# Masks and value bias of a sparse attention layer: from VectorE to ScalarE and TensorE

### What does this kernel compute?

```python
xn = layernorm(x)
x = x + causal_attention(xn) + top2_of_8_experts(xn)        # layer 0
xn = layernorm(x)
q, k, v = xn @ Wq.T + bq, xn @ Wk.T + bk, xn @ Wv.T + bv    # layer 1, 16 heads of 8
key_scores = xn @ Wks + bks
top_k_idx = top_k(where(causal, key_scores, -inf), 64)      # per query
top_k_idx = minimum(top_k_idx, position)
probs = softmax(q . k[top_k_idx] / sqrt(8))
x = x + (probs . v[top_k_idx]) @ Wo.T + bo + fp4_ffn(xn)
```

### What was edited?

The masks of the second layer are written by ScalarE: `Relu(1e30 * (rank - 63.5))` with scale and bias of the activation, positive where a key is masked and zero elsewhere; the matmul that adds a mask to the scores takes the negative identity for the identity. The value bias is added in PSUM by a matmul of a row of ones with the bias row, after each value matmul, and ScalarE copies the values out. The constants table gets the negative identity, the biases of the activations and a float32 table of ones.

```diff
+        "negative": -np.eye(P),
-        "slot_limit": (TOPK - 0.5 - (i % TOPK))[:, None],
+        "over_limit": np.full((P, 1), MASKED * (TOPK - 0.5)),
+        "over_slot_limit": MASKED * (TOPK - 0.5 - (i % TOPK))[:, None],
+        "ones32": np.ones((P, P)),
...
             def values_in1(b):
-                    last = nc.tensor.matmul(s0[:, blk(t)], xext[:, t, 0:P], wv1[:, :], start=True, stop=True)
+                    nc.tensor.matmul(s0[:, blk(t)], xext[:, t, 0:P], wv1[:, :], start=True, stop=False)
+                    last = nc.tensor.matmul(s0[:, blk(t)], cf("ones32")[0:1, :], bv1[0:1, :], start=False, stop=True)
...
             def gathered_in(b):
-                    last = nc.tensor.matmul(s0[:, 512 + P * t:640 + P * t], xgd[:, t].rearrange("p a r -> p (a r)"),
-                                            wv1[:, :], start=True, stop=True)
+                    nc.tensor.matmul(s0[:, 512 + P * t:640 + P * t], xgd[:, t].rearrange("p a r -> p (a r)"),
+                                     wv1[:, :], start=True, stop=False)
+                    last = nc.tensor.matmul(s0[:, 512 + P * t:640 + P * t], cf("ones32")[0:1, :], bv1[0:1, :],
+                                            start=False, stop=True)
...
-                    nc.tensor.matmul(part, cb("ident"),
+                    nc.tensor.matmul(part, cb("negative"),
...
```

On VectorE `values_own`, `values_gathered`, `masks` and `masks_turned` go. On ScalarE, at the same names of the order, come:

```diff
+            def masks(b):
+                act.wait_ge(maskA_psum, at(maskA_psum, b, 1))
+                nc.scalar.activation(mask_qk[:, 0:P + EXT], scores[0][:, 0:P + EXT], ACT.Relu, scale=-MASKED, bias=cf("over_limit"))
+                nc.scalar.activation(mask_qk[:, P + EXT:SLOTS], scores[0][:, 512:512 + 2 * EXT], ACT.Relu, scale=-MASKED,
+                                     bias=cf("over_limit")).then_inc(maskA_ready, 1)
+            def masks_turned(b):
+                act.wait_ge(maskB_psum, at(maskB_psum, b, 1))
+                nc.scalar.activation(mask_kq[:, :, :], scores[0][:, 0:T].rearrange("p (t q) -> p t q", t=NB), ACT.Relu,
+                                     scale=-MASKED, bias=cf("over_limit"))
+                nc.scalar.activation(mask_gq[:, :, :], scores[0][:, 512:896].rearrange("p (t q) -> p t q", t=NB - 1), ACT.Relu,
+                                     scale=-MASKED, bias=cf("over_slot_limit")).then_inc(maskB_ready, 1)
+            def values_own(b):
+                act.wait_ge(v_psum[1], at(v_psum[1], b, 1))
+                copy(vaug[1][:, :, :, 0:D], scores[0][:, 0:512].rearrange("p (t h d) -> p t h d", t=NB, d=D), v_ready[1])
+            def values_gathered(b):
+                act.wait_ge(vg_psum, at(vg_psum, b, 1))
+                for half in range(2):
...
+                    last = nc.scalar.activation(vgath[r, :, half::2, 0:D], vg, ACT.Copy)
+                last.then_inc(vgath_ready, 1)
```

More of the change, by code:

```diff
@@ L990, in exp_tile1 @@
                     mask = (mask_gq[:, t - 1, :] if h0 is None else mask_kq[:, t, :])
-                    nc.tensor.matmul(part, cb("ident"), mask.unsqueeze(1).broadcast_to([P, 4, P]), start=True, stop=False)
+                    nc.tensor.matmul(part, cb("negative"), mask.unsqueeze(1).broadcast_to([P, 4, P]), start=True, stop=False)
                     for k in range(4):
@@ L1382, in picks @@
                 last.then_inc(pick_ready, 1)
[L1384 to L1390, removed]
             def gathered_ahead(b):
@@ L1397, in gathered_ahead @@
                 last.then_inc(aheadg_ready, 1)
[L1399 to L1422, removed]
             def maxima1(b, n):
@@ L1532, in turn @@
                         normalize_tokens(b, 1, x1)
-                    elif name == "values_in1":
-                        values_own(b)
                     elif name == "ahead1":
@@ L1546, in turn @@
                         gathered_ahead(b)
[L1547 to L1551, removed]
                     elif name == "max1":
@@ L1668, in gathered_scores @@
                                      ACT.Identity, bias=bks[:, 0:1]).then_inc(srow_ready, 1)
+            def masks(b):
[15 more added lines that the diff above has]
+                for half in range(2):
+                    r = slice(TOPK * half, TOPK * half + TOPK)
+                    vg = scores[0][r, 512:896].rearrange("p (t h d) -> p t h d", t=NB - 1, d=D)[:, :, half::2, :]
+                    last = nc.scalar.activation(vgath[r, :, half::2, 0:D], vg, ACT.Copy)
+                last.then_inc(vgath_ready, 1)
             def exponentials1(b, n):
@@ L1739, in turn @@
                         gathered_scores(b)
+                    elif name == "gathered1":
+                        values_gathered(b)
+                    elif name == "values_in1":
+                        values_own(b)
+                    elif name == "masks_qk1":
+                        masks(b)
+                    elif name == "masks_kq1":
+                        masks_turned(b)
                     elif name == "turn_maxima1":
```

### Where does the old version spend its time?

The page is one execution under the profiler, slowest core; times in us unless marked ns, Lnnn a source line. Parts: engine busy times, 40 slices in busy tenths (PEclk is TensorE's granted clock), DMA queues, the critical chain, the costliest instruction groups (busy, mean ns, idle before and its releaser), DMA issues.

```text
span 646.1 us, 11602 instructions
## 1 busy us (share of the span) xinstructions
PE 535.4 (83%) x4469; PEld 357.5 (55%) x4469; DVE 454.1 (70%) x1148; ACT 272.2 (42%) x508; POOL 117.7 (18%) x214
## 2 busy tenths in 40 slices
PE   4896797898789899897888898997898895667686
PEld 3685334776556346775556346784565253445454
DVE  3698594689876785689777795788856556687531
ACT  4321484441243586440333785441343781402232
POOL 2610162100200163000200262000200561000200
PEclk9999598999999899999999999999999797867768
DMA  6510103033000104033000103040000000230000
GB/s 190 146 43 18 52 2 97 2 93 99 3 4 2 52 2 116 1 108 85 3 4 1 53 2 114 26 124 29 1 4 3 2 3 16 64 111 3 0 4 16
DMA packets 19830, 27.31 MB, mean 42 GB/s; under 512 B 3008, under 2 KB 18880, under 8 KB 19008
## 3 DMA queue, kind: packets, MB, share of 16 engines
q1 hardware_dynamic: 17664, 25.54, 13.6%
q10 hardware_dynamic: 2112, 1.05, 0.6%
HBM read 18.25 MB, written 7.93 MB: 41 GB/s over the span
## 4 chain that ended last, share of the span: by engine, by line
PE 49%; DVE 28%; ACT 8%; issue 8%; DMA 4%; POOL 1%; SPq 1%; ACTq 0%; DVEq 0%; POOLq 0%
PE gu_ps L773 5%; DVE negm L1430 5%; PE o_ps L858 4%; DVE negm L1353 4%; PE scores L841 4%; PE scores L991 3%; PE y_ps L792 3%; PE scores L974 2%; PE gu_ps L700 2%; PE scores L819 2%; PE scores L979 2%; PE o_ps L1020 2%; DMA qs<-negT 2%; ACT probs L1674 2%; PE scores L995 2%
## 5 line engine op out<-in xcount | busy, mean ns | idle before, releaser
L1818 POOL TENSOR_SCALAR_AFFINE_SELECT probs<-probs 128x128 f32<-128x128 f32 (+2 forms) x176 | 69.2, 399 | 134.2 <-ACT probs L1637 128.9
L1637 ACT ACTIVATE probs<-scores 128x512 f32<-128x512 f32 (+1 forms) x176 | 84.5, 574 | 17.0 <-PE scores L841 16.9
L1674 ACT ACTIVATE probs<-scores 128x1024 f32<-128x1024 f32 x44 | 44.6, 1024 | 78.8 <-PE scores L995 69.6
L1353 DVE TENSOR_REDUCE negm<-scores 128x1 f32<-128x512 f32 (+3 forms) x113 | 69.8, 664 | 9.3 <-PE scores L821 8.6
L1430 DVE TENSOR_REDUCE negm<-scores 128x4 f32<-128x768 f32 (+1 forms) x56 | 54.2, 991 | 16.8 <-PE scores L979 15.9
L773 PE MATMUL gu_ps<-wgu,xnT 128*128 128x256 f32 x224 | 58.7, 388 | 1.2 <-issue 1.2
L1845 POOL TENSOR_TENSOR probs<-probs,const 128x1024 f32<-128x1024 f32 x8 | 18.9, 2385 | 219.6 <-ACT probs L1674 219.6
L841 PE MATMUL scores<-qs,ks 99*128 99x512 bf16 (+3 forms) x256 | 50.8, 328 | 8.6 <-DVE kparts L1278 4.7
L858 PE MATMUL o_ps<-probs,vaug 128*16 128x128 f32 (+3 forms) x512 | 48.3, 474 | 1.7 <-ACT oraw L1593 1.5
L1622 ACT ACTIVATE sg<-gu_ps 128x256 f32<-128x256 f32 x56 | 21.5, 384 | 66.4 <-PE gu_ps L773 63.5
L974 PE MATMUL scores<-mask_qk,constb 128*128 128x384 bf16 (+1 forms) x112 | 43.2, 386 | 3.7 <-DVE negm L1430 3.5
(11 more groups left out here) (226 smaller groups left out, 1064.4 us busy)
## 6 DMA issues: line engine op xcount, KB each, us to landing
dq<-qparts SPq DMA_DIRECT2D x8, 384.0 KB, 2.5
qs<-dq SPq DMA_DIRECT2D x8, 384.0 KB
dk<-kparts SPq DMA_DIRECT2D x4, 528.0 KB, 2.9
ks<-dk SPq DMA_DIRECT2D x4, 528.0 KB
qs<-dq SPq DMA_DIRECT2D x8, 256.0 KB
dk<-kparts SPq DMA_DIRECT2D x4, 384.0 KB, 2.5
ks<-dk SPq DMA_DIRECT2D x4, 384.0 KB
ks<-dk SPq DMA_DIRECT2D x4, 352.0 KB
```

The lines of the kernel that those rows point to most:

```text
L1353: nc.vector.tensor_reduce(negm[0][:, qb, heads[0]:heads[0] + k], src, AX.X, ALU.max, negate=True).then_inc(max_done[0], 1)
L1637: nc.scalar.activation(half_probs(n)[:, 0:w], score_banks[n % 4][:, 0:w], ACT.Exp, scale=SCALE).then_inc(exp_done[0], 1)
L1674: nc.scalar.activation(probs[n % RING][:, :], scores[SCORE_TILES1.index(("exp1", n)) % 2][:, :], ACT.Exp, scale=SCALE).then_inc(exp_done[1 ...
L1818: nc.gpsimd.affine_select(diagonal, diagonal, [[0, len(heads)], [1, P]], ALU.is_ge, 0.0, base=0, channel_multiplier=-1).then_inc(later_zer ...
```

### How fast was the old version?

| | before |
|---|---|
| time, median of 3 runs (lowest to highest) | 647.62 us (640.36 to 649.64) |
| profiled execution: time, span | 647.86 us, 646.1 us |
| mean granted TensorE clock | 0.927 |
| TensorE matmul busy | 535.4 us (83%) |
| VectorE busy | 454.1 us (70%) |
| ScalarE busy | 272.2 us (42%) |
| GpSimd busy | 117.7 us (18%) |
| chain that ended last | TensorE 49%, VectorE 28%, ScalarE 8%, issue 8% |

### What was expected?

TensorE and VectorE were taken to pace each other in the middle turns, VectorE to hold the last. Sum: 2.6 + 3 x 1.0 = 5.6 us, from 647.6 to 642 us, range 633 to 649.

### Faster or slower?

Run time went up by 1.1%.

The change made the kernel slower: a median of 651.69 us (650.93 to 658.26, 4 runs) against 645.59 us (640.36 to 649.64, 4 runs) on the same chip, a ratio of 1.0113 with a 95% interval of 1.0064 to 1.0161. The profiled execution has a span of 650.4 us. Every ratio here leaves out runs in the chip's slower state; there was one, of 649.45 us, among the four of the kernel with the masks alone, whose median still counts it.

What follows compares the result with a forecast made beforehand.

Steps and rivals of the forecast that it cites:

- The price of the bias matmuls: Seven added bias matmuls per batch on TensorE: 0.7 us for three gathered, 0.9 for four others, 1.6 together.
- Where that cost lands: Perhaps 0.4 us shows in the last turn; in middle turns 1.6 us join TensorE against 3.7 leaving VectorE.
- The 1 us of gain in each middle turn: Three middle turns: 3.7 us leave VectorE, 1.6 join TensorE, nearer its limit; 1 us net gain taken for each.
- The last turn: VectorE holds the chain there; the whole 3.0 us should come off, and the quantization behind the masks moves up.
- the clock's: A quicker last turn could also keep a higher clock; counted only in the range.
- the net 2.6 us: Last turn's gain: 3.0 us off VectorE, with perhaps 0.4 us of bias matmuls showing.
- ScalarE has room: ScalarE's new work falls into its idle time; in the last turn it was busy 1.0 of 22 us.
- The way to a slower kernel that the prediction named: TensorE alone sets middle turns and ScalarE delivers late: about 656 us; slower by over 2% had chance 0.06.

### Why was the prediction wrong?

The forecast was 642 us, a gain of 5.6; the kernel became slower by 1.1% (651.7 us against 645.6). The main cause is that each one-row bias matmul stands between 128-row value matmuls, and TensorE loses time at every passage between the two forms, in a chain that everything behind waits for. With the bias as 128-row matmuls and all else as in the change, the kernel took 641.4 us, a ratio of 0.991 to the kernel before, where the change has 1.011; the eight matmuls of the own values took 1.89 us instead of 3.32.

**The price of the bias matmuls was the step that failed.** The prediction took it from the existing value matmuls, 0.83 us for three, and wrote 0.7 us for the three gathered ones and 0.9 for the four others, 1.6 us for each batch. That row shows equal matmuls following one another without a gap. In the change four value matmuls that were done in 1.16 us became eight that held TensorE 3.32 us, at full clock; with the gathered ones a batch's chain grew by 2.9 us, where 1.6 had been priced. By the runs a passage costs about 0.18 us, my estimate: 3.32 less 1.89 with equal rows, over eight passages, seven among the eight matmuls and one to the transposes behind them. With all one-row matmuls first and a single passage (the one ahead of them lies in a wait for ScalarE's score row), the same eight took 2.08 us, 0.19 more than with equal rows; four one-row matmuls in a row took 1.15 us, as long as four with 128 rows. The Trainium skill, on the page "TensorEngine Tiling (Array Packing)", section "Key Properties", says that a change of the tiling mode drains TensorE; the trace agrees so far that a passage between 1 and 128 rows costs time, but it doesn't show whether that is the mode or the weight load. The Trainium skill's page "TensorE: Matmul & The Clock Gate", section "LDWEIGHTS (loading the stationary operand)", has a weight load's time depend on its columns and not on its rows; the run with the one-row matmuls first agrees: their eight weight loads are busy 0.96 us, the eight of 128 rows behind them 0.97.

**Where that cost lands was also misjudged.** The prediction let 0.4 us of it show in the last turn and set it off against VectorE's work in the middle ones. But score row, values, transposes, ranks and masks wait for one another. From the score row to the turned mask (the rank chain) the kernel before took 31.7 us in each of the first three batches, in two profiles; the change took 34.6 wherever the clock held. So the chain grew by 2.9 us for each batch: 1.8 up to the score row of the gathered keys (the 64 best of all earlier blocks), where the matmuls of the batch's own values lie, and 1.1 behind it, where those of the gathered values lie. The turn, from one batch's turned mask to the next, went from 142.9 and 142.5 us to 146.7 and 146.8. With the values alone moved the chain grew as much, with the masks alone by nothing, with bias matmuls of 128 rows by 0.3 us.

**The 1 us of gain in each middle turn isn't there.** With the masks alone on ScalarE, VectorE is busy 446.3 us instead of 454.1, some 2 us less a batch, and TensorE has no matmul more. Still the rank chain takes 31.7 us, and the turns take 142.7 and 144.0, where the kernel before has 142.9 and 142.5, and 144.2 and 142.7 in a second profile. Some of the freed time became waiting. VectorE's products of the experts (row of the kernel before; busy us, mean ns, then the idle time ahead of them and its releasers)

```profile
L1343 DVE SCALAR_TENSOR_TENSOR hb<-sg,wtok,gu_ps 128x128 f32<-128x128 f32 x112 | 33.4, 342 | 9.4 <-ACT sg L1622 8.7
```

are the same in the change but for their waits:

```profile
L1349 DVE SCALAR_TENSOR_TENSOR hb<-sg,wtok,gu_ps 128x128 f32<-128x128 f32 x112 | 33.4, 342 | 18.4 <-ACT sg L1588 17.7
```

They wait for ScalarE's activations, 17.7 us instead of 8.7, and those wait for TensorE's matmuls. With the masks alone moved the idle time was 11.3 us, with the 128-row bias 13.9, in the second profile of the kernel before 10.2. In these turns VectorE was busy beside the path that sets their length, not on it.

**The last turn was right behind the gathered keys' score row, and not as a whole.** The prediction had 3.0 us come off there, since the masks stood behind a quantization on VectorE and TensorE waited, and 0.4 us added by the matmuls. From that score row to the first maxima (of the first score tile) the time fell from 16.3 us to 13.2, in two profiles of each kernel. With the masks alone moved it was 13.8, with the values alone 15.0. The first score matmul and the first maxima before

```profile
577.69 0.63 PE L974 MATMUL scores<-mask_qk,constb 128*128 128x512 bf16 x1
579.40 0.63 PE L974 MATMUL scores<-mask_qk,constb 128*128 128x512 bf16 x1
579.88 0.53 DVE L1242 TENSOR_TENSOR wgu<-hb,qscale 128x352 f32<-128x352 f32 x1
580.43 1.22 DVE L1430 TENSOR_REDUCE negm<-scores 128x8 f32<-128x1024 f32 x1
```

and in the change

```profile
592.19 0.39 PE L980 MATMUL scores<-mask_qk,constb 128*128 128x512 bf16 x1 [0.17 <-DMA ks<-dk]
593.09 0.38 PE L980 MATMUL scores<-mask_qk,constb 128*128 128x512 bf16 x1
593.36 1.23 DVE L1403 TENSOR_REDUCE negm<-scores 128x8 f32<-128x1024 f32 x1 [0.20 <-PE scores L985]
```

show that of the 3.1 us some 1.5 lie ahead of the first score matmul. Another 0.8 lie in the first tile's matmuls (1.71 us to the next tile's before, 0.90 in the change), which ran at a granted clock of 0.50 (1.2 GHz) before and of 1.00 in the change: that part is the clock's, which the prediction counted only in its range. The last 0.8 are the maxima, which before stood behind the quantization on VectorE. In the change the first score matmul waits for the keys' transfer, not for a mask; with 128-row bias matmuls the turned mask began 6.3 us after that score row instead of 9.3, and TensorE stood idle 2.16 us for the transfer. Ahead of the gathered score row the last batch became longer, 19.9 and 22.6 us instead of 17.2 and 17.3. Over both stretches 33.6 and 33.5 us became 35.8 and 33.1, so the net 2.6 us were not there.

**That ScalarE has room was right.** In the change it waits for TensorE ahead of each copy and mask, and the masks alone, on ScalarE, gave a ratio of 0.985. The way to a slower kernel that the prediction named had TensorE's added time lengthen the turns, which came true, and ScalarE late, which didn't.

**The sum.** Each kernel was profiled twice. In the second profiles the spans are 646.7 us before and 651.3 with the change: the start 0.7 us shorter, three rank chains 3 x 2.9 = 8.7 longer, the stretches between them 1.1 longer, the last batch up to its first maxima 0.4 shorter (2.7 longer up to the gathered score row, 3.1 shorter behind it), the end behind it 4.2 shorter; that makes 4.5 of the 4.6 us. The 2.7 are not the matmuls' alone: with the masks alone, and no bias matmul, the same stretch was 18.8 us instead of 17.2 at a granted clock of 0.70 instead of 0.86. In the first profile of the change the granted clock fell to 1.2 GHz behind the own values in two batches, which made two chains 1.6 us longer but no turn. What stays open is the end: behind the first maxima all six kernels do the same work, and the kernel before took 65.7 and 61.2 us for it, the six profiles with a changed kernel 56.9 to 60.1. The granted clock differs there (0.50 from 620 to 630 us in the first profile of the kernel before, 1.00 in that of the change), but whether the change brings the better clock wasn't settled. Most of what two other kernels gained against the first profile of the kernel before lies in this end: 5.6 of 6.5 us with the masks alone, 5.9 of 6.4 with 128-row bias matmuls. So the latter's 641.4 us come near the forecast of 642 by luck: its turns, 142.9 and 142.2 us, show no gain in the middle.

### What carries over to other kernels?

Price an added matmul from a row with the same neighbours, not from a run of equal ones: where its rows differ from those beside it, the matmuls around it slow down too (here 0.83 us for a pair instead of 0.45). To add a bias in PSUM between 128-row matmuls, use an identity and a bias that lies on all partitions, or run the small matmuls together. And before counting a busy engine's freed work as gain, look at what ends the waits of the others in that stretch: in the middle turns VectorE's 2 us a batch shortened no turn. In the last turn, where TensorE did wait for VectorE, the same move, with the gathered values, shortened the stretch behind the gathered score row by 3.1 us, of which 0.8 were the clock's.

### What did the runs show of the hardware?

- A one-row and a 128-row float32 matmul of 128 columns cost the same in a run of their kind (1.15 and 1.16 us for four), but 0.83 us for a pair when they alternate, against 0.45 for a pair with 128 rows each (three pairs from 262.82 to 264.16 us).
- The granted clock fell to 1.2 GHz behind the alternating matmuls in two batches of one profile of the change and in none of the first three batches of the other, nor with the values alone moved. What decides it was not found.
- The kernel before, run again, spent 4.5 us less behind the first maxima of its last batch (61.2 against 65.7 us); one profile of an end like this isn't enough to price it.
